# Softmax maxima as compact rows, two normalisations in one, and other turn tables, in a sixteen-sublayer transformer kernel

### What does this kernel compute?

```
x = x + _L0_attn_a_ref(_layernorm(x, axis=-1), ...)
    # inside, again first: h = _layernorm(x, ln1_g, ln1_b); src2 = _diff_attn(h, ...)
# L1a, L1b, L2a, L2b: 16 heads over 256 tokens, the core of each:
attn = jnp.einsum('bnhd,bmhd->bhnm', q, k)
attn = jax.nn.softmax(attn, axis=-1)
out = jnp.einsum('bhnm,bmhd->bnhd', attn, v)
x = x + _L3_attn_a_ref(_layernorm(x, axis=-1), L3_attn_a_norm_w, ...)
    # inside, again first: y = _rmsnorm(x, norm_w), and _rmsnorm divides by sqrt(mean(z*z) + 1e-6)
```

### What was edited?

**1. Maxima as compact rows.** `negmax` is gone, and `split_max` writes the three parts into 24 columns of `spare` (twice, for both halves of the partitions). `turn_maxima` transposes `spare` alone: two matmuls in each half instead of eight. ACT copies the result (256 columns, bf16) into `att_rows`, new in the arena. The queries are not touched; instead each unit adds four matmuls behind its four, which take the rows with `sel3` and accumulate onto the scores. `ones_rows` and its additions are gone.

**2. Two normalisations in one.** With mean m and variance v, the second normalisation of the first's result is one scaling of x by (v(1+e2) + e1 e2)^-0.5. `two_rstds_gpsimd` makes both factors with one power over four columns, and `two_normals_vector` writes `tok` first, raises `tok_ready`, and then writes `inner`.

**3. Other turn tables.** All four rows of `TURNS` are new, and so are the four numbers `late` (1, 2, 2, 4 become 3, 5, 6, 9).

```diff
-ARENA = 6900
+ARENA = 6920
...
-    "gpsimd": (1,
+    "gpsimd": (3,
...
-    "vector": (4,
-        "0000010100011110011101011001010100101011011001100101010011000011000110111111001000111000110111000111"
+    "vector": (9,
+        "0000110011001010101111100100100110110100010011110011001000010001011110011001101111101110001101110011"
...
+        def two_rstds_gpsimd(pool, step, eps, eps2):
+
+            for s in (yield step):
+                pool.wait_ge(*sig("stats_ready", s).next(pool))
+                v = mv[s][:, 0:TT, 1]
+                pool.nop(nofuse=True)
+                pool.tensor_scalar(rstd[s][:, 0:TT], v, eps, 1.0, ALU.add, ALU.mult)
+                pool_done(pool, pool.tensor_scalar(rstd[s][:, TT:2 * TT], v, 1.0 + eps2, eps * eps2, ALU.mult, ALU.add))
+                r = rstd[s][:, 0:2 * TT]
+                pool.tensor_tensor(r, r, minus_half[:, 0:2 * TT], ALU.pow).then_inc(*sig("rstd_ready", s).up())
+
+        def two_normals_vector(dve, step, src):
+
+            for s in (yield step):
+                dve.wait_ge(*sig("rstd_ready", s).next(dve))
+                for first, dst in ((TT, tok), (0, inner)):
+                    for t in range(TT):
+                        last = dve.tensor_scalar(dst[s][:, t, :], src[s][:, t, :], mv[s][:, t, 0:1],
+                                                 rstd[s][:, first + t:first + t + 1], ALU.subtract, ALU.mult)
+                    if dst is tok:
+                        last.then_inc(*sig("tok_ready", s).up())
+                dve_done(dve, last)
...
-                dve.tensor_copy(resid[s][:], tok[s][:])
-            yield from normal_vector(dve, 2, tok, inner, raises=None)
-            yield from stats_vector(dve, 3, inner)
-            yield from normal_vector(dve, 5, inner, tok)
+                dve_done(dve, dve.tensor_copy(resid[s][:], tok[s][:]))
+            yield from two_normals_vector(dve, 2, resid)
...
-                        act.activation(placed_to(s, 1, n, 0), placed(s, 1, 0), ACT.Identity,
-                                       bias=w["ones_rows"][:, 0:1]).then_inc(*sig("q_copied", s).up())
+                        act.activation(placed_to(s, 1, n, 0), placed(s, 1, 0), ACT.Identity)\
+                           .then_inc(*sig("q_copied", s).up())
+                    elif stage == "turn":
+                        act.wait_ge(*sig("maxT_ready", s).next(act))
+                        act.activation(att_rows(s, n), bank(s, 2 * n, SEQ), ACT.Identity).then_inc(*sig("maxT_copied", s).up())
...
-                for i in range(4 * half, 4 * half + 4):
-                    for qt in range(TT):
-                        last = pe.matmul(psum[s][:, i * SEQ + qt * P:i * SEQ + (qt + 1) * P],
-                                         negmax[s][:, qt, i * P:(i + 1) * P], w["identb"][:], start=True, stop=True)
+                for qt in range(TT):
+                    last = pe.matmul(bank(s, 2 * half, P, qt * P), spare[s][:, qt, :], w["identb"][:], start=True, stop=True)
...
+                rows_ = att_rows(s, pair // 4)
+                for kt in range(TT):
+                    q0 = P if a.causal and kt == 1 else 0
+                    for hh in range(2):
+                        r = slice(64 * hh, 64 * hh + 64)
+                        last = pe.matmul(bank(s, hh, SEQ - q0, kt * SEQ), w["sel3"][r, pair, :], rows_[r, q0:SEQ],
+                                         start=False, stop=kt == 1, skip_group_check=True)
...
-            def shift_queries(s, half):
-                q = att_buf(s)[0][:, half * 1024:(half + 1) * 1024]
-                dve.wait_ge(*sig("maxT_ready", s).next(dve))
-                dve.tensor_tensor(q, q, psum[s][:, half * 1024:(half + 1) * 1024], ALU.add)\
-                   .then_inc(*sig("q_shifted", s).up())
...
-            yield from rstd_gpsimd(pool, 1, 1e-5)
-            yield from rstd_gpsimd(pool, 3, 1e-6, rms=True)
+            yield from two_rstds_gpsimd(pool, 1, 1e-5, 1e-6)
```

More of the change, by code:

```diff
@@ L619, in split_max @@
         def split_max(dve, s, half, dst):
-            src, rest = (maxima[s][:, at + 16 * half:at + 16 * half + 16].rearrange("p (t n) -> p t n", t=TT)
+            src, rest = (maxima[s][:, at + 16 * half:at + 16 * half + 16].rearrange("p (t n two) -> p t n two", t=TT, two=2)
                          for at in (0, 32))
@@ L794, in weigh @@
                 if g == 0:
-                    pe.wait_ge(*sig("q_shifted", s).next(pe))
+                    pe.wait_ge(*sig("maxT_copied", s).next(pe))
                 if g == 3:
@@ L826, in unit @@
                         r = slice(64 * hh, 64 * hh + 64)
-                        last = pe.matmul(bank(s, hh, SEQ - q0, kt * SEQ), ks[r, pair * SEQ + kt * P:pair * SEQ + (kt + 1) * P],
-                                         qs[r, pair * SEQ + q0:(pair + 1) * SEQ], start=not a.causal, stop=True,
-                                         skip_group_check=a.causal)
+                        pe.matmul(bank(s, hh, SEQ - q0, kt * SEQ), ks[r, pair * SEQ + kt * P:pair * SEQ + (kt + 1) * P],
+                                  qs[r, pair * SEQ + q0:(pair + 1) * SEQ], start=not a.causal and kt == 0, stop=False,
+                                  skip_group_check=True)
+                rows_ = att_rows(s, pair // 4)
[5 more added lines that the diff above has]
+                                         start=False, stop=kt == 1, skip_group_check=True)
                 last.then_inc(*sig("st_ready", s).up())
@@ L906, in place_maxima @@
                 dve.wait_ge(*sig("max_taken", s).next(dve, 4))
[L907 to L914 removed]
+                n5 = spare[s][:].rearrange("p t (two r) -> p t r two", two=2)
+                split_max(dve, s, half, lambda part: n5[:, :, 8 * part + 4 * half:8 * part + 4 * half + 4])\
+                    .then_inc(*sig("max_split", s).up())
             def divide(s):
@@ L959, in att_vector @@
                         place_maxima(s, n)
-                    elif stage == "turn":
-                        shift_queries(s, n)
                     elif stage == "gather":
@@ L1631, in L3a_vector @@
             yield from stats_vector(dve, 0, resid)
-            yield from normal_vector(dve, 2, resid, inner, raises=None)
-            yield from stats_vector(dve, 2, inner)
-            yield from normal_vector(dve, 4, inner, tok, rms=True)
+            yield from two_normals_vector(dve, 2, resid)
             for s in (yield 6):
```

49 lines of the change are left out of this document (30 added, 19 removed).

### What does the profiler show before the change?

One profiled execution on the slowest core, in us unless ns is written; L12 is line 12 of the kernel. 1 busy time (PEld: TensorE's weight loads), 2 busy tenths in 40 slices (PEclk: granted clock), 3 DMA queues, 4 the chain that ended last, 5 costly groups with the idle time before them and its releaser, 6 DMA issues.

```text
span 8066.3 us, 101530 instructions
## 1 busy us (share of the span) xinstructions
PE 5410.1 (67%) x40706; PEld 3666.8 (45%) x40706; DVE 4893.0 (61%) x10032; ACT 2702.8 (34%) x4372; POOL 1740.8 (22%) x2062
## 2 busy tenths in 40 slices
PE   1778637786377864678647786377864778646876
PEld 0446324564245642456424554245542455424554
DVE  5774567645676456764567645775457754577545
ACT  0334313343133431334313343133431334313343
POOL 3220142201421014210142101421014210142101
PEclk9899768997689976899768988689976898868988
DMA  2000000000000000000000000000000000000000
GB/s 79 1 1 1 1 2 1 1 1 1 2 1 1 1 2 2 1 1 1 1 2 1 1 1 1 2 1 1 1 1 2 1 1 1 3 1 1 1 1 2
DMA packets 20232, 26.40 MB, mean 3 GB/s; under 512 B 4400, under 2 KB 16560, under 8 KB 19504
## 3 DMA queue, kind: packets, MB, share of 16 engines
q1 hardware_dynamic: 19760, 19.90, 0.7%
HBM read 17.80 MB, written 2.10 MB: 2 GB/s over the span
## 4 chain that ended last, share of the span: by engine, by line
PE 49%; DVE 33%; ACT 9%; POOL 5%; issue 4%; SPq 0%; DMA 0%; DVEq 0%; POOLq 0%; ACTq 0%
PE psum L423 6%; PE psum L1464 6%; PE psum L1482 5%; DVE maxima L900 5%; PE psum L1088 4%; PE psum L1119 3%; PE psum L1009 3%; PE psum L1052 3%; POOL rstd L383 2%; PE psum L405 2%; DVE arena L1245 2%; ACT arena L696 2%; PE psum L803 2%; DVE arena L474 2%; PE psum L742 1%
## 5 line engine op out<-in xcount | busy, mean ns | idle before, releaser
L382 POOL TENSOR_SCALAR rstd<-mv 128x2 f32<-128x2 f32 (+3 forms) x496 | 105.1, 212 | 5413.9 <-DVE mv L369 3595.1
L405 PE MATMUL psum<-ident,tok 128*128 128x128 f32 x416 | 110.6, 357 | 906.0 <-DVE tok L512 511.1
L696 ACT ACTIVATE arena<-psum 128x1024 f32<-128x1024 f32 (+1 forms) x512 | 497.1, 971 | 467.9 <-PE psum L827 467.8
L900 DVE TENSOR_REDUCE maxima<-psum 128x4 f32<-128x1024 f32 (+1 forms) x512 | 569.3, 1150 | 54.5 <-PE psum L776 51.4
L1245 DVE RECIPROCAL arena<-psum 128x256 f32<-128x256 f32 x256 | 449.6, 1756 | 194.6 <-PE psum L1088 190.9
L1464 PE MATMUL psum<-arena,L1f_w 128*128 128x256 f32 x2048 | 526.1, 382 | 0.0
L1482 PE MATMUL psum<-arena,L1f_w 128*128 128x256 f32 x2048 | 522.2, 379 | 0.0
L1009 PE MATMUL psum<-L0f_wqkv,arena 128*128 128x512 f32 x768 | 451.0, 708 | 89.6 <-DVE arena L1218 63.4
L383 POOL TENSOR_TENSOR rstd<-rstd,minus_half 128x2 f32<-128x2 f32 (+3 forms) x528 | 496.5, 940 | 44.2 <-POOL rstd L382 0.2
L405 PEld LDWEIGHTS psum<-ident,tok 128*128 128x128 f32 x416 | 55.8, 171 | 990.2 <-DVE tok L512 522.3
L1503 ACT ACTIVATE arena<-psum 128x512 f32<-128x512 f32 x512 | 305.5, 597 | 552.9 <-PE psum L1482 552.7
(11 more groups left out here) (374 smaller groups left out, 12768.5 us busy)
## 6 DMA issues: line engine op xcount, KB each, us to landing
L1f_w<-in_L1f_w SPq DMA_DIRECT2D x2, 2048.0 KB, 10.6
tok<-in_x SPq DMA_DIRECT2D x16, 128.0 KB, 2.2
out<-resid SPq DMA_DIRECT2D x16, 128.0 KB, 1.8
L0f_wqkv<-in_L0f_wqkv SPq DMA_DIRECT2D x2, 768.0 KB, 5.5
L3b_dec<-in_L3b_dec SPq DMA_DIRECT2D x1, 768.0 KB, 8.0
L0f_w<-in_L0f_w SPq DMA_DIRECT2D x2, 341.0 KB, 5.9
L0a_w<-in_L0a_w SPq DMA_DIRECT2D x2, 256.0 KB, 2.8
L0f_wo<-in_L0f_wo SPq DMA_DIRECT2D x2, 256.0 KB, 5.9
```

The lines of the kernel that those rows point to most:

```text
L405: last = pe.transpose(psum[s][:, b * BANK + i * P:b * BANK + (i + 1) * P], src(s, i), w["ident"][:])
L696: act.activation(p, src, ACT.Exp, scale=a.scale).then_inc(*sig("exp_done", s).up())
L900: dve.tensor_reduce(maxima[s][:, at:at + 4].rearrange("p (i h) -> p h i", h=2), psum[s][:, first * BANK:(first + 2) * BANK].rearrange("p ( ...
```

### How fast was the old version?

| what | us |
|---|---|
| median of three runs | 8066.61 |
| the profiled execution | 8068.1 |
| its span, first to last instruction | 8066.3 |
| one round (fourth), slot 0 start to slot 0 start | 1000 |
| PE busy over the span | 5410.1 (67%) |
| DVE busy | 4893.0 (61%) |
| ACT busy | 2702.8 (34%) |
| GpSimd busy | 1740.8 (22%) |

### What did the forecast say?

Bound by handoffs between engines, with a different leader in each stage. Attention -5.5, normalisations -5.5 and tables -8 make -19 us a round, -152 over eight rounds, +15 once: 8068.1 becomes 7930 us, range 7785 to 8080.

### Did it help?

Run time went down by 2.3%.

The changed kernel takes **7883.19 us** (median of four runs, 7880.73 to 7885.43); the kernel before took 8068.07 beside it. The ratio is 0.9773, with an interval of [0.9756, 0.9789]. So it is 185 us faster where 137 were forecast, and inside the range (7785 to 8080).

The account below looks back on a forecast made before the run.

Parts of the forecast that it names:

- DVE's relief: Attention: dropping the query shift (L913, 16 a round) from DVE saves 9.4 us a round, ends -19.4 and -4.
- B: L0a: DVE's stalls move with GpSimd's instructions, so the tables gain nothing; -11 us a round, 7995 us, chance 0.18.
- D: First L0f stage: L0a's rest lengthens it beyond 172 us; +7 us a round, 8140 us, chance 0.13.
- The normalisations alone: L0a and L3a: `tok` ready 2.8 and 2.9 us sooner, half of 11.4 counted: -5.5 us a round.
- The step on the turn tables: L0a: half of DVE's 15.1 us of stalls vanish beside PE's work: -8 us a round, ends -25 and +10.
- the 15 at the end: End of the run: slot 1, further behind, runs on alone for longer, +15 us once.
- The sum of attention: Attention: shift -9.4, transposes -6, ACT's copy +3.5, added matmuls +6.4, together -5.5 us a round, ends -20 and +13.
- the added matmuls: Attention units: four more matmuls cost 0.2 us in each of 32 units a round, +6.4, ends +13 and +25.
- the transposes: Transposes of the maxima: eight matmuls become two, -1.5 us a stage, -6 a round, ends 0 and -6.
- The sum itself: Whole kernel: attention -5.5, normalisations -5.5, tables -8, added up to -19 us a round over eight rounds, +15 once.
- A: Attention: DVE's relief counts in full; -38 us a round, a round under 965, 7780 us, chance 0.17.
- C: Attention units: their alternation leads, all 64 pay 0.4 us; 0 a round, 8080 us, chance 0.10.

Follow-up runs that it names:

- +145: The changed kernel with each unit's four added matmuls written a second time on half the partitions, with zero weights: 8029.56 us, +145 against the changed kernel.

### Why was the prediction right or wrong?

**What was right.** Sign and range; handoffs as the bound; the copy (382 ns); `tok` 0.93 us after the copy of x starts (forecast: 0.9); units 1.73 us apart where one slot is at work (forecast 1.7); the L0a stage 121 (118), with two of the three small lines named down to their minima (L508 and L521, once L492 and L505; the third, L528, once L512, went up); DVE's relief, -75 forecast, and 67 for as much work put back.

That the total lies in the range is in part luck. By the runs in order (the tables alone, then with the normalisations, then the whole) the parts are -34, -74 and -75 where -49, -44 and -44 were forecast: misses of 15 to 31 us, one against the other two. Two of the forecast's own signs of being wrong were met: stalls under lines of L0f and L3f (B), and a first L0f stage over 172 us (D).

**The normalisations alone** came to -45 against -44, and that is in part luck too. The forecast took half of the shorter waiting, as much of it in L3a as in L0a. Measured, L0 gives 6.2 us a round and L3 0.3. In L0a the edit also takes away the stall of the second scaling, 41 us in the run, which the forecast had booked under the turn tables (5.2 of its 15.1 us). No run parts this stall from the shorter waiting.

**The step on the turn tables** failed in its reason, and by 15 us in its size (-49 with the 15 at the end, against -34). It took the stalls of L0a to vanish beside PE's work; they moved to L0f and L3f, as rival B had it, and their sum rose from 25.7 to 30.5 us a round. The gain came all the same, 5.7 us a round where 8 were forecast, but the shorter L0a doesn't account for it, as the first L0f took it back; its cause stays open. Eight rounds of 5.7 are 46 us, so the longer end costs some 12 of them, an estimate, against the 15 forecast. The forecast had no term for PE's clock: with the tables alone PE was busy 14.8 us more in the fourth round. D's sign, a first L0f stage over 172, was met, at 173, but its price was paid by slot 0 alone.

**The sum of attention** was the largest miss: -44 forecast, -75 to -82 measured beside the new tables, +10 with DVE's copy under the old. Of its terms, the added matmuls were priced somewhat low: 0.2 for half of the units (+51) where a further four cost 0.22 in 0.6 of them, +71 by the medians and +65 by the ratios. The copy's place on ACT, against DVE, is worth 27, and a delay of 80 us there costs 15 at most, so the missing gain doesn't lie in the way from the maxima to the next scores. With -67 for the relief and +71 for the matmuls, some -80 are left for the transposes (forecast -48), the waits for the shift, and the faster neighbours on PE. These three weren't separated by a run; the rows above bear out the last two.

**The sum itself** took the parts as additive. They aren't: alone they are -34, -45 and +10, together -183. The normalisations are worth -45 alone and -67 to -74 beside the tables. Part of this is the joined form that they replace there: with the tables alone DVE stands and waits for GpSimd for 18.7 us in the run ahead of L0a's second scaling, against 1.2 in the kernel before. The forecast had half of their 11.4 us a round on the path; beside the new tables it is 67 to 74 of 91.

**The rivals.** A (7780) is out: the round is 972, not under 965, and 155 us of DVE work cost 67. C's mechanism is real and priced above, but does not lead. B's mechanism was seen and outweighed. D's stage got longer, and the slots made it up elsewhere.

### What carries over to other kernels?

Where an order is written out by hand, an edit can be worth something only together with an order made for it: compact rows were +10 us under the old and about -80 under the new. With the very same edit it was +10 and -57. So build "the order alone" and "the edit alone" before pricing either, and compare PE's busy time as well as its idle time: most of the difference was there. Where two engines share a lock, reckon a new order's stalls as moved, not removed. Where a part comes out as forecast, look at its rows all the same: the normalisations did so by a stall that was booked elsewhere. Work added to PE between two handoffs costs most of its own time (here 0.6 to 0.9), less if it keeps the shape and the partitions of its neighbours.

### What was not expected of the hardware?

- Four matmuls of 256 columns in bf16 follow their like at 0.22 us and another shape, or other partitions, at 0.31. Over 2048 added matmuls this accounts for 51 of the 74 us between +71 and +145.
- GpSimd's power takes 1.01 us over four columns, where each of the two before took 0.70 over two.
- The same PE instructions took 5410 us of busy time in one order and 5551 in another, with the mean granted clock at 0.832 and 0.813.
